# A two-layer tower on one core: new queue orders, and constant matmuls in the last row's stages

## The chip, the core and the metric

One core of a Trainium2 chip runs the whole program. Its engines are PE (TensorE: matmuls, and PEld, its weight loads), DVE (VectorE), ACT (ScalarE), POOL (GpSimd) and SP (SyncE), which issues most DMAs. The metric is the time of one execution on the device in microseconds (us), less is better. A measurement is the median of some executions.

## What is computed

The input is 8 sequences ("rows", `b` = 0 to 7) of 512 token ids. For each token: gather its embedding, geo and visit features from one table, fuse them by two small gelu layers and a layernorm; then layer 0 and layer 1. Cut to what matters, for one row of 512 tokens of 64 features:

```python
h0 = emb + 0.1 * token_features                      # stage T
h1 = h0 + attention(layernorm(h0))                   # stage A: 4 heads of 16
h2 = h1 + shared_ffn(x2) + moe_top2(x2)              # stage B: x2 = layernorm(h1), 8 experts, 256 wide
s  = x3 + mamba(x3)                                  # stage C: x3 = layernorm(h2), 128 channels, 16 states
y  = layernorm(s); y = layernorm(y + ffn(y))         # stage D
h3 = h2 + y
h4 = h3 + moe_top2(layernorm(h3))                    # stage D: 8 experts, 128 wide
```

Mamba's core is a scan over the 512 tokens, `h = exp(dt*A)*h + dt*B*x`, for 128x16 channel states, made as 16 groups of 128 partitions. All is computed in float32, with attention's products split into bf16 parts.

## The kernel before

A row's 512 tokens lie as two halves of 256 beside each other, 64 features of each on 64 of the 128 partitions, so most tiles are 128x256. The rows run through the stages T, A, B, C and D as in a pipeline; E is ScalarE's and SP's part of C (the decays `exp(dt*A)`, steps `decay_k`). The steps of a stage are listed in `STAGES` (L88), with the last row's own forms in `steps_of` (L103). There, experts of stage D use two PSUM pairs in turn, so that `up1_e` stands ahead of `down1_(e-1)`.

What each engine does next is written out by hand: `ORDER` (L117) holds for each engine one string, whose letters say of which stage the next piece is. `turns` (L335) takes for each letter the next piece of that stage, row after row. A step is cut into pieces where it has a `yield`. Engines run their queues in order and wait on semaphores (`sem`, counted by `PER`, L56), so the order decides what stands behind a wait, and only the semaphores decide the time. PE's string has 976 pieces, ACT's 712, DVE's 1184, POOL's 336, SP's 304.

ScalarE holds one set of function tables at a time. `table` (L508) loads a set where it differs from the one loaded last (recorded as L510): gelu for T, B and D, exp for A and the decays E, silu for C.

The scan (stage C): SP spreads `dt` and `dt*x` from memory into `dA` and `dX` (rings of four, L389 and L396); ACT makes the decay (L640); DVE multiplies (L930) and scans (L943); POOL multiplies by C (L488); PE sums groups of four (`ysum`, L1279). Ahead of it stand a layernorm (`ln3a`, `ln3b`, `ln3c`), `inproj` (L1256), `xproj` (L1264, L1265) and `dtproj` (L1269); behind it `yout` (L1286).

A layernorm is three steps on PE with other engines between them: `ln_a` centres (L1020, one 128x128 matmul on 256 columns), ACT squares, `ln_b` sums (L1029), DVE and POOL make the reciprocal root (L712, L453), `ln_c` spreads it (L1040), DVE multiplies (L724). Stage D is `ln4`, `fc1` (two chunks, L1299), `fc2` (L1305), `ln5`, `ln6`, `logit1` (L1185), the router on DVE, `mask1` (a transpose, L1215, and two groups that spread the mask, L1192, each copied by ACT), and per expert `up1` (L1315), gelu on ACT (L658), `down1` (L1324), times mask on DVE (L984), sum on POOL (L496); then `turn` (L1331) and the store.

PSUM has eight banks: T0 and D0 (`pTD`), A0, A1, B0, B1, C0, C1. In the last row stage D uses pTD, pA and pB, stage C pC and A0. Every matmul goes through `mm` (L1003). A matmul in f32 is recorded as two. `LAST` (L100) is row 7.

Of the kernel before, what the change touches and what calls it, by code (L numbers as in the profile page):

```python
# [99 lines left out]
LAST = NB - 1  # L100


def steps_of(stage, row):  # L103
# [5 lines left out]
    if stage == "D" and row == LAST:  # L109
# [14 lines left out]
        "BTBAADACABDCTDBAATBADBTADBTDABTDBATDATDAAAADTAADBDABAAAAAAAADAADBADBADADBDABDDBDCCBDCCDBDCBDBDAABDCA"
        "BDCAADBAADBACTDBTDCTDBTABADACBDTCDBAATBAADABTDTBDABDTBADATDTAADAATADAADABABAAAAAADAAADBADBADDBDABDAD"
        "BDCCBDCDBCDBDCBDBDCBADACADBAADBACABDAADBADACAADABDBADBADBADBADBDCDACDAADAADADAAABDBDADADAADABDBDAAAA"
        "ADABDBADBABDBDCCBDCCBDCBDBDBDCBDCBDBCDBBDCBDBBBDBDBBDBBDBBDCBDCBBDBDBDBBDDBDDDDDDDDDDDDDDDDCCDCCDCDC"
        "DCDCDCDDDDCDCDDDDDDDDDDDDCDDDCDDDDCDDDCDDCDDDDDDDDDDDDDDDDDDDDDDDDDDDDDDDDDD"
# [1300 lines left out]
```

## Time and profile before

| what | us |
|---|---|
| median of three runs | 993.34 |
| lowest and highest of them | 981.33, 994.13 |
| the profiled execution's own time | 986.68 |
| its span, first to last instruction | 984.9 |
| mean granted clock of TensorE, of full speed | 0.826 |
| row 7's last stage, from its first L1020 at 923.93 to the end | 61.0 |

The profile is of one execution. Engines' times are busy times; a wait is idle time. The granted clock is the share of TensorE's pulses that the chip lets through: 1.00 is 2.4 GHz, 0.50 is 1.2 GHz. In the timeline a row is a group of like instructions (x4: four), with its start, its length from first start to last end, and in brackets the engine's idle time before it and who ended it. The end of a matmul is modelled and holds a tail in which the next one can already run.

### The profile page before, as it was taken

How to read it: one execution, taken by the hardware profiler on the slowest of the kernel's cores; microseconds unless marked ns; L12 is line 12 of the kernel's file. 1: busy time of each engine (PE TensorE's matmuls, PEld its weight loads, DVE VectorE, ACT ScalarE, POOL GpSimd, SP SyncE). 2: the span in 40 equal slices, each digit the busy share in tenths (PEclk: the TensorE clock that was granted, in tenths of full speed). 3: DMA queues.
4: the chain of work that ended last, by engine and by line, in shares of the span. 5: the costliest groups of instructions: out<-in, count | busy, mean ns of one | idle time of the engine just before them, and what ended most of it. 6: DMA issues, size and time to landing. Idle time of an engine off the chain costs nothing.

```text
span 984.9 us, 13886 instructions
## 1 busy us (share of the span) xinstructions
PE 748.1 (76%) x4992; PEld 369.3 (37%) x5010; DVE 632.8 (64%) x1420; ACT 594.7 (60%) x903; POOL 404.5 (41%) x372
## 2 busy tenths in 40 slices
PE   3478987876986899789967997798769855755656
PEld 1234533431641355245423453344235421321232
DVE  3152643696587866996788678866695478369321
ACT  1116457476567748784978386846784868358312
POOL 5202310246325731673276314651374258128302
PEclk9988988597997899789978996899789965855655
DMA  4110200844119423642373216410750085067000
GB/s 162 27 35 13 62 1 1 200 121 104 46 37 239 105 55 94 176 108 53 101 183 94 54 59 167 139 49 6 201 162 7 10 214 140 6 165 198 5 1 5
DMA packets 51573, 88.86 MB, mean 90 GB/s; under 512 B 10800, under 2 KB 14384, under 8 KB 51376
## 3 DMA queue, kind: packets, MB, share of 16 engines
q1 hardware_dynamic: 49968, 85.49, 32.6%
q0 software_dynamic: 1536, 2.49, 1.6%
q8 instruction: 39, 0.64, 0.3%
q14 instruction: 30, 0.25, 0.1%
HBM read 79.56 MB, written 8.39 MB: 89 GB/s over the span
## 4 chain that ended last, share of the span: by engine, by line
PE 40%; ACT 25%; DVE 13%; issue 8%; DMA 8%; POOL 5%; SPq 1%; POOLq 0%; DVEq 0%; another core or an unknown queue 0%; ACTq 0%
ACT L510 7%; DMA dA<-d_scr 4%; DVE hst L943 4%; ACT dA L640 4%; PE pB L1239 3%; PE pB L1248 3%; ACT P L574 3%; ACT hid L581 3%; PE pA L1139 2%; PE pC L1279 2%; PE pTD L1324 2%; PE pA L1118 2%; PE pA L1147 2%; PE pTD L1315 2%; PE pTD L1040 2%
## 5 line engine op out<-in xcount | busy, mean ns | idle before, releaser
L488 POOL TENSOR_TENSOR hc<-hst,Cr 128x512 f32<-128x512 f32 x128 | 199.9, 1563 | 93.5 <-DVE hst L943 88.5
L453 POOL TENSOR_TENSOR ln_rs<-ln_ve,neg_half 128x4 f32<-128x4 f32 x56 | 59.6, 1066 | 238.3 <-DVE ln_ve L712 198.9
L943 DVE TENSOR_TENSOR_SCAN hst<-dA,pC 128x512 f32<-128x512 f32 x128 | 154.8, 1210 | 3.2 <-POOL hc L488 1.9
L510 ACT ACT_TABLE_LOAD x110 | 141.1, 1283 | 2.7 <-PEq L1423 0.7
L930 DVE TENSOR_TENSOR pC<-dX,Br 128x512 f32<-128x512 f32 x128 | 110.0, 860 | 14.5 <-DMA dX<-d_scr 12.4
L581 ACT ACTIVATE hid<-pB,wts 128x512 f32<-128x512 f32 x128 | 81.0, 684 | 59.7 <-PE pB L1239 59.4
L480 POOL TENSOR_TENSOR acc<-acc,ye 128x256 f32<-128x256 f32 x56 | 44.0, 786 | 144.0 <-DVE ye L887 143.0
L640 ACT ACTIVATE dA<-dA,a_neg 128x512 f32<-128x512 f32 x128 | 88.2, 715 | 21.1 <-DMA dA<-d_scr 20.6
L574 ACT ACTIVATE P<-pA 128x512 f32<-128x512 f32 x118 | 70.3, 596 | 46.2 <-PE pA L1139 42.1
L783 DVE TENSOR_REDUCE nmax<-pA 128x1 f32<-128x512 f32 x128 | 83.5, 684 | 20.3 <-PE pA L1118 19.4
L1248 PE MATMUL pB<-hid,wts 128*64 128x256 f32 x512 | 72.4, 406 | 21.2 <-ACT hid L581 21.1
L1139 PE MATMUL pA<-QS,KS 128*128 128x512 bf16 x100 | 49.1, 491 | 48.3 <-ACT P L574 48.1
L1239 PE MATMUL pB<-x,wts 64*128 64x256 f32 x512 | 77.1, 422 | 8.3 <-DVE ye L887 7.2
L1324 PE MATMUL pTD<-hidb,wts 128*64 128x256 f32 x240 | 48.4, 489 | 29.6 <-ACT hidb L658 23.7
L1315 PE MATMUL pTD<-lnoD,wts 64*128 64x256 f32 x240 | 52.8, 525 | 15.0 <-DVE yeb L984 12.7
L1239 PEld LDWEIGHTS pB<-x,wts 64*128 64x128 f32 x512 | 46.7, 196 | 33.2 <-DVE ye L887 16.0
L658 ACT ACTIVATE hidb<-pTD,wts 128x512 f32<-128x512 f32 x60 | 41.2, 687 | 29.4 <-PE pTD L1315 29.2
L887 DVE SCALAR_TENSOR_TENSOR ye<-pB,wts,mbc 128x256 f32<-128x256 f32 x56 | 26.8, 478 | 38.8 <-PE pB L1248 38.6
L1147 PE MATMUL pA<-P,vsb 128*32 128x512 f32 x256 | 51.4, 910 | 0.0
L1248 PEld LDWEIGHTS pB<-hid,wts 128*64 128x64 f32 x512 | 32.4, 142 | 50.6 <-ACT hid L581 36.3
L1139 PEld LDWEIGHTS pA<-QS,KS 128*128 128x128 bf16 x118 | 12.0, 102 | 102.7 <-ACT P L574 82.9
L1118 PE MATMUL pA<-KS,QS 96*128 96x512 bf16 x128 | 46.7, 416 | 4.8 <-DMA KS<-qk_scr 2.4
(249 smaller groups left out, 1313.7 us busy)
## 6 DMA issues: line engine op xcount, KB each, us to landing
dA<-d_scr SPq DMA_DIRECT2D x128, 256.0 KB, 3.9
dX<-d_scr SPq DMA_DIRECT2D x128, 256.0 KB, 4.4
d_scr<-hc SPq DMA_DIRECT2D x16, 256.0 KB, 2.0
wts<-in_weights SPq DMA_DIRECT2D x1, 3240.0 KB, 10.4
qk_scr<-P SPq DMA_DIRECT2D x16, 192.0 KB, 2.8
KS<-qk_scr SPq DMA_DIRECT2D x48, 64.0 KB
...
```

Of the source, the lines that this page charges most:

```text
L488: g.tensor_tensor(hc[:, k, :], hst[:, k % 2, :], Cr[:, :], ALU.mult).then_inc(sem["hc_ready"], 1)
L510: nc.scalar.preload_act_table_set(name)
L574: act(P[:, k % 8, :], score_banks(b)[k % len(score_banks(b))], ACT.Exp, scale=DH ** -0.5).then_inc(sem["exp_done"], 1)
L581: act(hid_of(b, e)[:, ch, :].rearrange("p (x c) -> p x c", x=2), expert_pairs(b)[e % len(expert_pairs(b))][:, :, HALF * ch:HALF * ch + HAL ...
L640: act(dA[:, k % RA, :], dA[:, k % RA, :], ACT.Exp, scale=a_neg[:, k:k + 1]).then_inc(sem["da_ready"], 1)
L783: v.tensor_reduce(nmax[:, 2 * n + i:2 * n + i + 1], pA[:, i, :], AX.X, ALU.max, negate=True).then_inc(sem["max_done"], 1)
L930: tt(pC[:, k % 2, :], dX[:, k % RX, :], Br[:, :], ALU.mult).then_inc(sem["dbu_ready"], 1)
L943: v.tensor_tensor_scan(hst[:, k % 2, :], dA[:, k % RA, :], pC[:, k % 2, :], 0.0, ALU.mult, ALU.add).then_inc(sem["scanned"], 1)
L1139: mm(ring[k % len(ring)], KS[:, h, 128 * kt:128 * kt + 128], QS[:, h, :], start=True, stop=True).then_inc(sem["s2_done"], 1)
L1239: last = mm(bank[:, x_, HALF * ch:HALF * ch + HALF], w("w1_0", half(x_), (at, at + 128)), x2[half(x_), :], start=True, stop=True)
L1248: last = mm(bank[half(x_), 0, 0:HALF], w("w2_0", cols=(64 * (2 * e + ch), 64 * (2 * e + ch) + 64)), hid_of(b, e)[:, ch, HALF * x_:HALF * x ...
L1315: last = mm(pair[:, x_, 0:HALF], w("w1_1", half(x_), (128 * e, 128 * e + 128)), x6[half(x_), :], start=True, stop=True)
```

## The change

Two things. The five strings of `ORDER` are replaced by others: the same letters in another order, for all engines and from the first row to the last. And a new function `spare` (behind `logit1`) issues, for row 7 alone, one f32 matmul of the identity (128x128) on the first 256 columns of a weight, into half a PSUM bank that nobody reads: B0 in stage C, C0 in stage D. It waits for nothing and nothing waits for it. It stands behind each of the three steps of `ln3`, `ln4`, `ln5` and `ln6`, behind `inproj`, `xproj`, `dtproj` and `yout`, both chunks of `fc1`, `fc2`, `logit1`, the three pieces of `mask1`, and each `up1` and `down1`: 39 in all.

Of the strings one line each is shown, ScalarE's that holds the scans of rows 6 and 7, and SP's first; the rest is changed in like manner.

```diff
--- before
+++ after
@@ ORDER
     "PE": (
...
     "Activation": (
...
-        "DBBBCBBDBDBBDCDBBCCCCDBBBDDEEEEDDDEDEEDEEDEEDEEDEEDEDCDCDDDCDCCCCDDDEEEDEDDEDEEEDEEDEEEDEEDEDDDDDDDD"
+        "BBBDBBCBDBBDCDBCCDBCCBDBBDDEDEDDEEEDEEEDEEEDEEDEEDEDDCDCDDDCDCCCCDDDEDEDDEEDEEEDEEEDEEEDEEDEDDDDDDDD"
...
     "DVE": (
...
     "Pool": (
...
     "SP": (
-        "AAAAACCCAEEEECCCCCCECECECECECECECECECECEEAACCCEEEECCCCCCECECECECECECECECECECEEAADCCCEEEECCCCCCECECEC"
+        "AAAAAACCCEEEECCCCCCECECECECECECECECECECEEAACCCEEECCCCECCECECECECECECECECECECEEAADCCCEEEECCCCCCECECEC"
...
@@ -1018,6 +1018,8 @@
                         pe.wait_ge(sem["out_ready"], nth("out_ready", b, 0))
                     pe.wait_ge(sem[ready], nth(ready, b, k))
                     mm(bank[:, 0:HALF], centre[:, :], x(b), start=True, stop=True).then_inc(sem[side + "_centred"], 1)
+                    if j >= 3:
+                        spare(b, B0 if j == 3 else C0)
                 return fn
 
             def ln_b(j):
@@ -1028,6 +1030,8 @@
                     for c in range(2):
                         last = mm(bank[:, HALF + 2 * c:HALF + 2 * c + 2], ln_sq[:, n, 128 * c:128 * c + 128], halfmean[:, :], start=True, stop=True)
                     last.then_inc(sem[side + "_var"], 1)
+                    if j >= 3:
+                        spare(b, B0 if j == 3 else C0)
                 return fn
 
             def ln_c(j):
@@ -1040,6 +1044,8 @@
                             last = mm(bank[half(x_), HALF + 128 * c:HALF + 128 * c + 128],
                                       ln_rs[:, n, 2 * c + x_:2 * c + x_ + 1].to_broadcast([128, 64]), ident[:, :], start=True, stop=True)
                     last.then_inc(sem[side + "_bc"], 1)
+                    if j >= 3:
+                        spare(b, B0 if j == 3 else C0)
                 return fn
 
             def tok(b):
@@ -1184,6 +1190,11 @@
                     for x_ in range(2):
                         last = mm(pTD[:, x_, E * t:E * t + E], x6[half(x_), 128 * t:128 * t + 128], w("wr1", half(x_)), start=True, stop=True)
                 last.then_inc(sem["lg1_done"], 1)
+                spare(b, C0)
+
+            def spare(b, bank):
+                if b == LAST:
+                    mm(bank[:, HALF:S], ident[:, :], w("w1_0", cols=(0, HALF)), start=True, stop=True)
 
             def mask_bc(n, e, out_):
 
@@ -1213,6 +1224,7 @@
                     pe.wait_ge(sem["gelu1"], nth("gelu1", b, 1))
                 pe.wait_ge(sem["mp1"], nth("mp1", b))
                 nc.tensor.transpose(pair[0:96, 0, 0:64].bitcast(bf16), mk3[:, 1, :, :].rearrange("p i t -> p (i t)"), identb[:, :]).then_inc(sem["mt1_done"], 1)
+                spare(b, C0)
                 yield
                 pe.wait_ge(sem["mt1_in"], nth("mt1_in", b))
                 for i in range(2):
@@ -1222,6 +1234,7 @@
                     for e in range(4):
                         last = mask_bc(1, 4 * i + e, pair[:, e // 2, HALF * (e % 2):HALF * (e % 2) + HALF])
                     last.then_inc(sem["mbc1_done"], 1)
+                    spare(b, C0)
 
             def up0(b, e):
                 pairs = expert_pairs(b)
@@ -1255,6 +1268,7 @@
                     for x_ in range(2):
                         last = mm(pC[:, x_, HALF * i:HALF * i + HALF], w(name, half(x_)), x3[half(x_), :], start=True, stop=True)
                 last.then_inc(sem["in_done"], 1)
+                spare(b, B0)
 
             def xproj(b):
                 pe.wait_ge(sem["sz_ready"], nth("sz_ready", b))
@@ -1263,10 +1277,12 @@
                     pe.wait_ge(sem["step_in"], 1)
                 mm(pC[:, 0, :], w_step[:, :], u[:, :], start=True, stop=True).then_inc(sem["dtp_done"], 1)
                 mm(pC[:, 1, :], w("w_xb"), u[:, :], start=True, stop=True).then_inc(sem["xb_done"], 1)
+                spare(b, B0)
 
             def dtproj(b):
                 pe.wait_ge(sem["br_ready"], nth("br_ready", b))
                 mm(pC[:, 1, :], w("w_xc"), u[:, :], start=True, stop=True).then_inc(sem["xc_done"], 1)
+                spare(b, B0)
 
             def ysum(b):
                 if y_bank(b) is C0:
@@ -1285,6 +1301,7 @@
                 for x_ in range(2):
                     last = mm(pC[half(x_), 1, 0:HALF], w("w_out"), ybuf[:, HALF * x_:HALF * x_ + HALF], start=True, stop=True)
                 last.then_inc(sem["out_done"], 1)
+                spare(b, C0)
 
             def fc1(b):
                 for ch in range(2):
@@ -1297,6 +1314,7 @@
                     else:
                         pe.wait_ge(sem["yln"], nth("yln", b))
                     mm(fc_banks(b)[ch % len(fc_banks(b))], w("fc1", cols=(128 * ch, 128 * ch + 128)), ylz[:, :, :], start=True, stop=True).then_inc(sem["fc1_done"], 1)
+                    spare(b, C0)
 
             def fc2(b):
                 pe.wait_ge(sem["fc1_act"], nth("fc1_act", b))
@@ -1304,6 +1322,7 @@
                     for x_ in range(2):
                         last = mm(pD[half(x_), 0, 0:HALF], w("fc2", cols=(64 * ch, 64 * ch + 64)), hidb[:, ch, HALF * x_:HALF * x_ + HALF], start=(ch == 0), stop=(ch == 1))
                 last.then_inc(sem["fc2_done"], 1)
+                spare(b, C0)
 
             def up1(b, e):
                 pair, n = moe_pair(b, e), 2 if b == LAST else 1
@@ -1314,6 +1333,7 @@
                 for x_ in range(2):
                     last = mm(pair[:, x_, 0:HALF], w("w1_1", half(x_), (128 * e, 128 * e + 128)), x6[half(x_), :], start=True, stop=True)
                 last.then_inc(sem["hid1_done"], 1)
+                spare(b, C0)
 
             def down1(b, e):
                 pe.wait_ge(sem["gelu1"], nth("gelu1", b, e + 1))
@@ -1323,6 +1343,7 @@
                 for x_ in range(2):
                     last = mm(pair[half(x_), 1, 0:HALF], w("w2_1", cols=(64 * e, 64 * e + 64)), hidb[:, e % 2, HALF * x_:HALF * x_ + HALF], start=True, stop=True)
                 last.then_inc(sem["w2_1_done"], 1)
+                spare(b, C0)
 
             def turn(b):
```

## Rows read from the trace of the kernel before

**Rows 1.** The page: PE's busy time, and its granted clock in forty slices.

```profile
PE 748.1 (76%) x4992; PEld 369.3 (37%) x5010; DVE 632.8 (64%) x1420; ACT 594.7 (60%) x903; POOL 404.5 (41%) x372
...
PEclk9988988597997899789978996899789965855655
```

**Rows 2.** The page: the chain that ended last, by engine and by line.

```profile
PE 40%; ACT 25%; DVE 13%; issue 8%; DMA 8%; POOL 5%; SPq 1%; POOLq 0%; DVEq 0%; another core or an unknown queue 0%; ACTq 0%
ACT L510 7%; DMA dA<-d_scr 4%; DVE hst L943 4%; ACT dA L640 4%; PE pB L1239 3%; PE pB L1248 3%; ACT P L574 3%; ACT hid L581 3%; PE pA L1139 2%; PE pC L1279 2%; PE pTD L1324 2%; PE pA L1118 2%; PE pA L1147 2%; PE pTD L1315 2%; PE pTD L1040 2%
```

**Rows 3.** Windows: length, busy us (count) of PE, PEld, DVE, ACT, POOL; clock, DMA.

```profile
804.00:832.00 28.00, 13.86 (x48) 4.59 (x48) 25.34 (x29) 27.03 (x30) 23.70 (x18) 0.50 0.68 181
842.00:860.00 18.00, 13.00 (x56) 6.57 (x56) 6.31 (x14) 6.88 (x13) 2.00 (x2) 0.85 0.04 8
909.00:912.50 3.50, 3.37 (x14) 1.00 (x16) 3.43 (x5) 3.45 (x5) 3.06 (x4) 0.50 0.17 61
...
919.50:922.80 3.30, 1.55 (x13) 0.55 (x11) 2.07 (x4) 0.69 (x1) 0.72 (x1) 1.00 0.00 0
922.90:984.90 62.00, 37.98 (x163) 18.09 (x163) 12.43 (x51) 11.85 (x21) 8.81 (x11) 0.50 0.02 5
962.00:979.00 17.00, 13.76 (x50) 5.10 (x52) 2.72 (x7) 4.12 (x6) 4.34 (x6) 0.50 0.00 0
```

**Rows 4.** Timeline of PE, 922 to 985: start us, length us, what.

```profile
923.93 1.22 PE L1020 MATMUL pTD<-sres,centre 128*128 128x256 f32 x2 [0.52 <-DVE outs L991]
...
925.90 1.02 PE L1029 MATMUL pTD<-halfmean,ln_sq 128*128 128x2 f32 x4 [0.75 <-ACT ln_sq L528]
...
928.27 1.12 PE L1040 MATMUL pTD<-ident,ln_rs 128*64 128x128 f32 x8 [1.35 <-POOL ln_rs L453]
...
930.79 3.78 PE L1299 MATMUL pTD<-xz,wts 128*128 128x512 f32 x4 [1.40 <-DVE xz L959]
...
935.35 1.98 PE L1305 MATMUL pTD<-hidb,wts 128*64 128x256 f32 x8 [0.78 <-ACT hidb L648]
...
956.65 0.34 PE L1215 MATMUL pB<-identb,mk 128*96 128x128 bf16 x1 [1.09 <-DVE mk L872]
957.35 1.06 PE L1192 MATMUL pB<-mt,sel_m 128*64 128x128 bf16 x16 [0.36 <-ACT mt L602]
...
962.31 1.23 PE L1315 MATMUL pTD<-lnoD,wts 64*128 64x256 f32 x4 [0.85 <-DVE yeb L984]
963.46 1.12 PE L1324 MATMUL pA<-hidb,wts 128*64 128x256 f32 x4
965.17 1.23 PE L1315 MATMUL pA<-lnoD,wts 64*128 64x256 f32 x4 [0.59 <-DVE yeb L984]
```

**Rows 5.** Timeline of PE, 838 to 880, at the full clock.

```profile
842.46 0.70 PE L1020 MATMUL pC<-h,centre 128*128 128x256 f32 x2 [0.21 <-DVE sres L955]
843.00 0.59 PE L1020 MATMUL pTD<-sres,centre 128*128 128x256 f32 x2
...
844.46 0.61 PE L1029 MATMUL pTD<-halfmean,ln_sq 128*128 128x2 f32 x4
...
846.85 0.66 PE L1040 MATMUL pTD<-ident,ln_rs 128*64 128x128 f32 x8 [0.32 <-POOL ln_rs L453]
...
852.90 1.09 PE L1305 MATMUL pTD<-hidb,wts 128*64 128x256 f32 x8 [0.78 <-ACT hidb L648]
```

**Rows 6.** Timeline of PE, two earlier stretches at the full clock.

```profile
443.83 0.65 PE L1324 MATMUL pTD<-hidb,wts 128*64 128x256 f32 x4
...
764.82 0.64 PE L1192 MATMUL pB<-mt,sel_m 128*64 128x128 bf16 x16 [0.36 <-ACT mt L594]
...
766.06 1.12 PE L1299 MATMUL pTD<-xz,wts 128*128 128x512 f32 x2 [0.60 <-DVE xz L959]
```

**Rows 7.** Groups by line, ACT: the table loads.

```profile
L510 ACT ACT_TABLE_LOAD x110 | 141.1, 1283 | 2.7 <-PEq L1423 0.7
```

**Rows 8.** Waits, whole span: us in total, times, longest.

```profile
PE pTD L1053 <- DMA rows<-in_table,ids_c: 19.1, 4, 11.7
```

More of the change, by code:

```diff
@@ L124 @@
[L124 to L128, printed above, removed]
+        "TTTTTTTTTTTTATTTTAATAATAATAATAAAAAAAATATAAATAATAAAAAAAAAAAAAAATATATABABTBTBBBTBBBTBTBTAABAABAABAABAB"
@@ new lines @@
+        "AABABAATBAATBBATBBABAAAAAATAABATACATCAAACACAAAAACACTABABTBTBTBTBBBTBTBAATBAABAATAAAAABAAAABABBABABAA"
+        "AAAAAATABTABTAAAAAAAAABTABABATBABCCCBCTBCTDBCDBCBDCTBDCBDABDABATDBADAABADABACDABDCBADATAATABABABTABD"
+        "ADAAAAAAAABDADABDAADADAAAAADADBADBADBDCCDCBDCADBCDBDCBDCDBDBCBDCDBTDBAATBDAACDAABCABAATDABDBAATAADBA"
+        "DBATDBADBTDABTDATBAAAAAAATABATABAATAAAAAAABABABTCCDCBDCADBDCBDBCDCBDBDBDCBDCDBDBADABDAABDAABDABDCADA"
+        "ACDBADABATDAATDTBDATBDATDBTDATBDTBDBTDAADAADADAAADABABATAAATAAAATADBDABABDADADBDBCDCCDCBDBDBDCBDCDBC"
@@ L129 @@
+        "DBDCBDCDBADABDABAAACADAABCDBDATDAATDAATBDATBDTADTBDADTBTDABTDABDAADAATATAAABABATAADADAAAAABDDBADBADA"
+        "DBABCCDCCDBDCBDCBDCDBDCBDABDCDBAADBDAABDBADCDBCDBAADADBADBAADAABADBADBDABDDAADAADADAAAAABDADABDAADAD"
+        "AAAAADDBDABDAADDBDCCDCBDCBDCDBCDBCDBBCDBDBBDBCDBDBBDBBDBCBDCBDBBDBDBDBBDDBDDDDDDDDDDDDDDDDCCDCCDDCDC"
+        "DCDCDCDDDDCDCDDDDDDDDDDDDDCDDCDDDDCDDCDDCDDDDDDDDDDDDDDDDDDDDDDDDDDDDDDDDDDD"
     ),
     "Activation": (
-        "TTTTTTAAATTTTTTAAAAAAAAAAAAAAAAAAAAAAAAATTTABATATBBBBBTBBBBBBTBBAATACAAAAAACAAAAAAAAAAATAAAAACTCCTCA"
@@ L137 @@
-        "DBBBCBBDBDBBDCDBBCCCCDBBBDDEEEEDDDEDEEDEEDEEDEEDEEDEDCDCDDDCDCCCCDDDEEEDEDDEDEEEDEEDEEEDEEDEDDDDDDDD"
+        "TTTTTTAAATTTTTAATAAAAAAAAAAAAAAAAAAAAAAATTBAATABBBTBTBBBBBBTBBAAAAAAAAAAAABTAAAAACAAAAAACAACTCCTBAAA"
+        "TTBBBBBTBCCBBBAAAEAAEAEAAEAAAAAABTAEAAEEAEAAAEAAAEAEBTEEEBTEEBAAABTTDCBBDCBDBDBDBCBCDCCCTBBAAAEEAAEA"
+        "AAAAAEAAADDBAEDAAEDAEDAAEAEEAAAEAEDBEEEDEBDDBADAABDCDBBCDTBCBCCBDBTDCCDBTDBAADBTATEAAEEAEAAAAAAEAAEB"
+        "AEAAETAEAAEAAAEAAEEBEEEBDBDDAADBDACDBBDCDBBDBBDCDBCCDCCTBDTTBAADTDTBDADEEEAAEAAAADAAEAAAEBAEAAEAEAAT"
@@ new lines @@
+        "ABDCCADDAAACCCAACBAAAAATABTTTDDDDDCCCCCCCCCDDDDDDCBCCCCCCDCCCCCCCCACDCACCBCACDCCBDADCCABADCAABDCBBDB"
+        "BCCBBDBBBBBBBCBCCDAAACTDDAAAAAAACAAAAABCCACAADACAABCDAAAAADDDBTADCBDDCCCCTCCCCCCCTTTTBCCCCCCCCCCCCCA"
+        "CCACBCATCACCBTTTDDDDDDDDDDDCCBAACBAADCBBBBDBBBBBBCCBBBBDCCDCAAACDAAAAAABDAAADAAACBADAACACDCCTCAAABDA"
+        "AAADDATCBCDTBTDCCDDDCCCDCCCCDDCBTTTCCCCTCCCCCCCTTADDDDDBCCACDDDDDDCACACBCCDBCAATDAACBBCBBDBBBCBBBBDB"
+        "BBCDCCDCCCDABAAACAAAAAADAAABCDCCAACDAAATDDACBCAAATAAADABCDCATDDDBTCCDCTTDDTCCCCCCCCCTBCCTTCCDDDDDCCC"
@@ L164 @@
+        "ECECECECECECECEEAADCCCEEECCCCECCECECECECECECECECECECEEAADCCCEEECCCCECCECECECECECECECECECECEEAADCCCEE"
+        "ECCCCECCECECECECECECECECECECEEDCCCEECCCCEECCECECECECECECECECECECEEDCCCEECCCCEECCECECECECECECECECECEC"
         "EEDD"
```

41 lines of the change are left out of this document (13 added, 28 removed).

## The prediction

> **What bounds the kernel now.** I read the page first: PE is busy 76% of the span, no engine more, and its clock line shows full speed or nearly so in most slices but 5 to 8 tenths in the last fifth [rows 1]. No engine bounds the whole kernel; the chain that ended last is made of PE 40%, ACT 25% and DVE 13%, and 7% of it are ScalarE's table loads [rows 2]. So I read stretches. From 922.9 us to the end only row 7's last stage is left: 62.00 us at a granted clock of 0.50, the lower of the two levels (1.2 GHz), with DVE, ACT and POOL busy a fifth of it or less [rows 3]. The timeline shows one dependent chain there: each PE group ends, another engine reads it, PE starts the next. In the scan of row 6 (804 to 832 us) ScalarE is the bound, 27.03 of 28.00 us [rows 3]. Its string alternates there between decays (exp tables) and row 5's expert gelus, with a table load at each change [rows 7].
>
> **Part 1, spare matmuls.** Each is one f32 matmul of 128x128 on 256 columns. Its kin is L1020. At the full clock two such groups stand back to back, 842.46 and 843.00 [rows 5]: 0.54 us for one more group ahead of the next. At the lower clock the nearest distance from a group of 256 columns to the group behind it is 962.31 to 963.46 [rows 4]: at most 1.15 us. From below a spare costs nothing, where PE waits longer than that anyway. There are 39: six in row 7's stage C (three in the layernorm, in_proj, x_proj, C projection), 33 behind its output projection and in stage D.
>
> What covers them in stage D. Behind a layernorm's groups PE idles 0.75, 1.35 and 1.40 us before the next [rows 4], and a group's busy time includes a tail in which the next can already enter; these nine cost nothing at either clock. Behind fc2, yout and the last down they cost nothing. Between the two fc1 chunks, and between up and the down of the expert before, there is no gap: the spare lies in the chain there. Behind logit1, up1_0 and up1_1 the spares push the transposing matmul of mask1, which now has 1.09 us of idle time before it [rows 4]. If all of them run at the lower clock, three spares of up to 1.15 less that idle and the tails push it some 1.5 us. Behind the transpose and the second mask group they cost up to 0.9 and 0.95 us at the lower clock, and next to nothing at the full one.
>
> What the full clock gives, lower [rows 4] against full [rows 5, 6]:
> - a layernorm: 1.22 to 0.70, 1.02 to 0.61, 1.12 to 0.66, so 1.4 us, three times 4.2;
> - fc1: 3.78 for both chunks. At full clock 1.12 each, the second entering 0.1 before the first ends, and one spare 0.54 between: 2.7, so 1.1 less;
> - fc2: 1.98 to 1.09, 0.9 less;
> - the two mask groups: 1.06 to 0.64 each, 0.8 less;
> - the expert loop. Now 2.86 us each (962.31 to 965.17): up 1.15 to the down behind it, down 1.12, then 0.59 for the DVE step. With spares at full clock: up 0.54, spare 0.54, down 0.65, 0.59, that is 2.32. Five rounds give 2.7, the last pass 0.3 (one expert more). The spare behind down ends about when DVE's step does. At the lower clock with spares: up to 1.15 more per round, 6.9 over six.
>
> logit1 and the last turn are small and left out. All at full clock: 4.2+1.1+0.9+0.8+2.7+0.3 = 10.0 us less. All at the lower clock: 1.15+1.5+0.9+0.95+6.9 = 11.4 us more. The sign hangs on the clock.
>
> **Does the clock come?** Ahead of the rise at 912.6 PE was busy 3.37 of 3.50 us; in the expert loop, 962 to 979, it is busy 13.76 of 17.00 us and stays at 0.50 [rows 3]. The loop as it is doesn't gain the clock; with the spares its gaps of 0.59 us are filled, and up, spare, down, spare is unbroken work at the lower clock. fc1 with its two spares is over 5 us unbroken, logit1 to up1_1 with spares about as long. I expect the full clock from one of these. To keep it takes less: 919.5 to 922.8 ran at 1.00 with PE busy 1.55 of 3.30, after which it fell [rows 3]. A layernorm at full clock has 0.70+0.61+0.66 us of groups, and 3x0.54 of spares on top; that is more work than the stretch that lost the clock had, but not so much more that I trust it through two layernorms in a row. So: first layernorm half at full clock (0.7), fc1 partly (0.4 more), fc2 full (0.9), second layernorm full (1.4), third half (0.7), transposing matmul pushed 0.5, masks full (0.8), loop 2.8. Sum: -0.7+0.4-0.9-1.4-0.7+0.5-0.8-2.8 = **-6.4 us**.
>
> The Trainium skill, "TensorE: Matmul & The Clock Gate", section "Why this matters for your kernels", makes it a matter of not leaving PE idle for long between bursts. By that alone the last stage now, with gaps of 1.4 us at most in the rows shown, should run at full clock, which the 0.50 of its 62 us contradicts; with spares it would give the whole 10.0, and that is the first rival below.
>
> **The six spares in stage C.** From 842 to 860 the clock is 0.85 [rows 3]. PE is busy 13.00 of 18.00 us, with row 6's fc1 queued behind in_proj and its spare. The two or three spares in the way cost 0.54 each; what they keep of the clock (a layernorm 1.4, part of in_proj and C projection) is as much. I take 0, bounds -2 and +3. The scans that follow are paced by DMA and ScalarE; no spare stands in ysum or row 6's experts.
>
> **Part 2, the order.** All five engines' queues are permuted, none of their instructions is added, and only table loads change in number. Followed along ScalarE's string, a load stands wherever the set changes: 110 before, as profiled [rows 7], and 106 after. One load is 1.283 us, and 7% of 984.9, about 69 of 141.1 us, lies on the chain [rows 2]: half. Four fewer give 4 x 1.283 x 0.49 = **-2.5 us**, bounds 0 and -5.1. This is plausible by place: in the ScalarE-bound scan of row 6 the new string runs decays 5 to 10 in threes instead of twos, so one round of two loads goes. PE's queue carries the other risk: row b's token stage must end before its qkv. Counted in pieces of PE's string the slack for rows 5, 6 and 7 falls from 30, 30 and 33 to 8, 12 and 23; a piece is worth about 1 us (984.9/976). PE now waits up to 11.7 us for gathered rows [rows 8]. Bounds for order beyond the loads: +25 if such lateness hits three rows, -15 if waits of the same size go.
>
> **Sum.** -6.4+0-2.5 = -8.9 us. The profiled execution took 986.68 (span 984.9): 977.8. It stands 6.7 under the median 993.34 of runs from 981.33 to 994.13. Profiled run and the three average 988.9; less 8.9 I forecast **980**.
>
> **Rivals.**
> - Full clock in all of the last stage: for it, the spare groups double PE's work in the gaps; against it, the fall at 922.8 after 3.3 us with short groups. 988.9-10.0-2.5 = 976.
> - The spares never bring the clock and lie in the chain: speaks for it that 13.76 of 17.00 stayed at 0.50; against it, with spares no gap is left. Place: expert loop and fc1. 988.9+11.4+1.1-2.5 = 999, slower than before. It decides if the granted clock stays 0.50 through the loop.
> - The order makes a token stage late: the slack above speaks for it, that gathers are issued ahead against it. 10 to 25 us: 990 to 1005, centre 996.
> - The order shortens waits of rows 1 to 6 by 10 or more: with ScalarE busy only 594.7 us there is room. 970 or less.
>
> **How the numbers follow.** Forecast 0.45, full clock 0.15, never 0.10, late token stage 0.15, better order 0.15. A measurement tells about 2% here: under 973.5 is faster, over 1013 slower. Faster: all of the better order, a part of the first two: 0.27. Slower: the far end of the late stage and of the never case with scatter: 0.09. Same 0.64. Range 958 to 1000: it takes in both clock bounds and most of the order's, and leaves out some 2 in 10.
>
> **What would show it.** Windows of the last stage: granted clock 1.00 in the expert loop, rounds of about 2.3 us in place of 2.86, and the stretch from row 7's first L1020 to the end about 55 us in place of 61. ACT L510 x106. Row 6's and 7's scans no longer, and no new wait of PE for gathered rows or of row 5 to 7's qkv for the token layernorm. I am wrong if rounds are 3.3 us or more, or if the part before 922 us moves by more than 10 us.

## The result, and the profile after

| | before | after |
|---|---|---|
| median of the runs | 993.34 (981.33 to 994.13) | 953.49 (951.88 to 962.45) |
| profiled execution: its time / span | 986.68 / 984.9 | 953.49 / 951.7 |
| mean granted clock | 0.826 | 0.871 |
| row 7's first L1020 starts at | 923.93 | 897.34 |
| from there to the end | 61.0 | 54.4 |

The ratio is 0.9665, 95% interval 0.9605 to 0.9725: faster, by more than the forecast 980 and outside its range (958 to 1000). Of the 33.2 us between the spans, 6.6 lie in the last stage and 26.6 ahead of it. The changed kernel run again:

> The changed kernel itself, for a comparison on one chip. If its first measurement stands: 950 to 957, ratio 0.960 to 0.972. If the spares are worth the same 7 us on the new strings as in the last stage's rows, and the rest of their 14 us was luck of three runs: 958 to 962.

Measured: 955.81 (952.22 to 959.77), ratio 0.968 (0.964 to 0.9719). The first result stands.

The page after, PE and its clock, the chain by engine and by line (before: [rows 1, 2]):

```profile
PE 744.1 (78%) x5071; PEld 369.4 (39%) x5088; DVE 640.1 (67%) x1420; ACT 590.2 (62%) x899; POOL 408.6 (43%) x372
...
PEclk9988989979997799789988998799779975965599
...
PE 46%; ACT 24%; DVE 14%; DMA 7%; issue 6%; POOL 3%; SPq 0%; POOLq 0%; another core or an unknown queue 0%; DVEq 0%; ACTq 0%
ACT L510 7%; PE pB L1261 5%; DMA dA<-d_scr 5%; PE pB L1252 5%; ACT hid L581 4%; ACT dA L640 3%; DVE hst L943 3%; PE pC L1295 3%; PE pTD L1334 3%; ACT P L574 2%; PE pTD L1344 2%; DVE nmax L783 2%; PE pA L1145 2%; PE pA L1124 2%; PE pTD L1044 2%
```

PE is as busy as before in us, in a shorter span. The clock line ends in 5 5 9 9 where it ended in 5 6 5 5: the last stage now runs at full clock but for its beginning. In the middle the digits are like those of before.

Windows of the last stage after (before: the row 922.90:984.90 of [rows 3]):

```profile
897.30:951.70 54.40, 44.50 (x225) 22.47 (x225) 12.02 (x50) 11.85 (x21) 8.82 (x11) 0.88 0.03 6
...
900.00:905.00 5.00, 4.46 (x14) 2.18 (x14) 1.25 (x3) 0.00 (x0) 1.02 (x1) 0.50 0.01 3
905.00:910.00 5.00, 4.79 (x15) 2.16 (x14) 0.00 (x0) 1.37 (x2) 0.00 (x0) 0.66 0.00 0
910.00:951.70 41.70, 32.76 (x191) 16.24 (x189) 10.61 (x46) 9.82 (x17) 7.81 (x10) 0.97 0.02 4
930.00:940.00 10.00, 10.00 (x50) 4.38 (x52) 1.93 (x4) 3.08 (x5) 2.90 (x4) 1.00 0.01 2
```

The clock is 0.50 until some way behind 905 and 0.97 from 910 on. In the expert loop, 930 to 940, PE is busy all of 10.00 us. Timeline of PE after (before: [rows 4]; L1020, L1031 and L1044 are the layernorm's three groups, L1316 fc1, L1323 fc2, L1226 and L1203 the masks, L1197 the spare):

```profile
897.34 0.70 PE L1020 MATMUL pTD<-sres,centre 128*128 128x256 f32 x2 [0.52 <-DVE outs L991]
...
898.78 1.01 PE L1031 MATMUL pTD<-halfmean,ln_sq 128*128 128x2 f32 x4 [0.18 <-ACT ln_sq L528]
...
901.15 1.12 PE L1044 MATMUL pTD<-ident,ln_rs 128*64 128x128 f32 x8 [0.29 <-POOL ln_rs L453]
...
903.67 2.07 PE L1316 MATMUL pTD<-xz,wts 128*128 128x512 f32 x2 [0.25 <-DVE xz L959]
905.53 1.06 PE L1197 MATMUL pC<-wts,ident 128*128 128x256 f32 x2
906.39 1.91 PE L1316 MATMUL pTD<-xz,wts 128*128 128x512 f32 x2
...
909.08 1.08 PE L1323 MATMUL pTD<-hidb,wts 128*64 128x256 f32 x8 [0.21 <-ACT hidb L648]
...
911.69 0.70 PE L1020 MATMUL pTD<-ff,centre 128*128 128x256 f32 x2 [0.90 <-DVE ff L966]
...
913.14 0.61 PE L1031 MATMUL pTD<-halfmean,ln_sq 128*128 128x2 f32 x4 [0.32 <-ACT ln_sq L528]
...
915.09 0.66 PE L1044 MATMUL pTD<-ident,ln_rs 128*64 128x128 f32 x8 [0.80 <-POOL ln_rs L453]
...
926.29 0.26 PE L1226 MATMUL pB<-identb,mk 128*96 128x128 bf16 x1 [0.32 <-DVE mk L872]
...
928.72 0.64 PE L1203 MATMUL pB<-mt,sel_m 128*64 128x128 bf16 x16 [0.49 <-ACT mbc L606]
```

The first layernorm begins at full clock (0.70) and loses it (1.01, 1.12); fc1 is at the lower clock (2.07 to the spare, 1.91); the second layernorm has 0.70, 0.61, 0.66, as [rows 5], and so has the third. The critical chain in the loop, as start, length, what:

```profile
936.21 0.66 PE pTD L1334 x4
936.87 0.63 PE pC L1197 x2
937.50 0.58 PE pA L1344 x4
938.08 0.63 PE pC L1197 x2
```

One expert takes 2.50 us (0.66+0.63+0.58+0.63), before 2.86, forecast 2.32. Both spares of a round stand in the chain: PE never waits for DVE's step any more.

The two rows of the forecast's other checks, table loads and gathered rows (before: [rows 7, 8]):

```profile
L510 ACT ACT_TABLE_LOAD x106 | 136.0, 1283 | 2.6 <-PEq L1444 0.7
```

```profile
PE pTD L1059 <- DMA rows<-in_table,ids_c: 18.0, 3, 11.5
```

106 loads, as followed from the string. PE's wait for gathered rows is what it was. Row 6's scan takes 36 us (798 to 834) before and 36 after (773 to 809): no longer, and no shorter. So the 26.6 us lie somewhere else.

### The profile page after: what moved, and what is told of

The parts are those of the page before. It is cut to its first block, busy times and chain, and to the rows that moved or that the text cites. A ratio compares the mean times of both kernels' runs of the same rounds, so it can differ in the third digit from the quotient of the medians.

```text
span 951.7 us, 14039 instructions
## 1 busy us (share of the span) xinstructions
PE 744.1 (78%) x5071; PEld 369.4 (39%) x5088; DVE 640.1 (67%) x1420; ACT 590.2 (62%) x899; POOL 408.6 (43%) x372
## 4 chain that ended last, share of the span: by engine, by line
PE 46%; ACT 24%; DVE 14%; DMA 7%; issue 6%; POOL 3%; SPq 0%; POOLq 0%; another core or an unknown queue 0%; DVEq 0%; ACTq 0%
ACT L510 7%; PE pB L1261 5%; DMA dA<-d_scr 5%; PE pB L1252 5%; ACT hid L581 4%; ACT dA L640 3%; DVE hst L943 3%; PE pC L1295 3%; PE pTD L1334 3%; ACT P L574 2%; PE pTD L1344 2%; DVE nmax L783 2%; PE pA L1145 2%; PE pA L1124 2%; PE pTD L1044 2%
## 5 line engine op out<-in xcount | busy, mean ns | idle before, releaser
L488 POOL TENSOR_TENSOR hc<-hst,Cr 128x512 f32<-128x512 f32 x128 | 203.1, 1589 | 81.9 <-DVE hst L943 77.0
L943 DVE TENSOR_TENSOR_SCAN hst<-dA,pC 128x512 f32<-128x512 f32 x128 | 154.8, 1212 | 5.0 <-ACT dA L640 2.9
L510 ACT ACT_TABLE_LOAD x106 | 136.0, 1283 | 2.6 <-PEq L1444 0.7
L930 DVE TENSOR_TENSOR pC<-dX,Br 128x512 f32<-128x512 f32 x128 | 106.1, 830 | 10.2 <-DMA dX<-d_scr 7.3
L1261 PE MATMUL pB<-hid,wts 128*64 128x256 f32 x512 | 79.7, 438 | 23.2 <-ACT hid L581 22.8
L1344 PE MATMUL pTD<-hidb,wts 128*64 128x256 f32 x240 | 46.1, 468 | 22.2 <-ACT hidb L658 19.1
L1334 PE MATMUL pTD<-lnoD,wts 64*128 64x256 f32 x240 | 50.2, 501 | 16.9 <-DVE yeb L984 16.0
L496 POOL TENSOR_TENSOR accb<-accb,yeb 128x256 f32<-128x256 f32 x48 | 39.1, 814 | 55.7 <-DVE yeb L984 55.5
L1261 PEld LDWEIGHTS pB<-hid,wts 128*64 128x64 f32 x512 | 34.6, 150 | 58.2 <-ACT hid L581 36.5
L984 DVE SCALAR_TENSOR_TENSOR yeb<-pTD,wts,mbc 128x256 f32<-128x256 f32 x60 | 28.7, 479 | 34.5 <-PE pTD L1344 34.4
```

What stands on the lines that cost most here:

```text
L488: g.tensor_tensor(hc[:, k, :], hst[:, k % 2, :], Cr[:, :], ALU.mult).then_inc(sem["hc_ready"], 1)
L510: nc.scalar.preload_act_table_set(name)
L930: tt(pC[:, k % 2, :], dX[:, k % RX, :], Br[:, :], ALU.mult).then_inc(sem["dbu_ready"], 1)
L943: v.tensor_tensor_scan(hst[:, k % 2, :], dA[:, k % RA, :], pC[:, k % 2, :], 0.0, ALU.mult, ALU.add).then_inc(sem["scanned"], 1)
L1261: last = mm(bank[half(x_), 0, 0:HALF], w("w2_0", cols=(64 * (2 * e + ch), 64 * (2 * e + ch) + 64)), hid_of(b, e)[:, ch, HALF * x_:HALF * x ...
L1334: last = mm(pair[:, x_, 0:HALF], w("w1_1", half(x_), (128 * e, 128 * e + 128)), x6[half(x_), :], start=True, stop=True)
```

## Experiments

Each median stands beside runs of the kernel before on the same chip. Of the strings the diffs show a line.

### The two parts apart

`order_only`: the kernel before with the new strings, no spare.

```diff
-        "TTTTTTTTTTTTATTTTAATAATAATAATAAATAAAAATATAAATAAAAAAAAAAAAAAAATATATATATABTBTBTBBBTBBBBTBTAABBAATBAABB"
+        "TTTTTTTTTTTTATTTTAATAATAATAATAAAAAAAATATAAATAATAAAAAAAAAAAAAAATATATABABTBTBBBTBBBTBTBTAABAABAABAABAB"
...
```

> The new strings alone, without the spare matmuls. Theory 1 (the order carries the gain): about 26 us under the kernel before, with row 6's turn near 896 us in the trace as after the whole change, and the last stage, from row 7's first L1020 to the end, back at 61 us. Rival (the spares carry it, and the earlier landmarks came with them): within 5 us of the kernel before. My prediction had the order at 2.5 us.

Measured: 967.11 against 991.19, ratio 0.9772 (0.9717 to 0.9826). `spares_only`: the changed kernel with the five strings of before.

> The 39 spare matmuls with the strings of before. Theory 1: 6 to 8 us under the kernel before, the last stage 54 to 55 us, everything ahead of row 7 unchanged within 1 us. Rival: 25 us or more under it.

Measured: 987.43 against 991.19, ratio 0.9957 (0.9929 to 0.9984).

From row 7's first L1020 to the end `order_only` takes 61.0 us (904.00 to 965.0), as before, and `spares_only` 55.8 (931.16 to 987.0). The spares give 5.2 us there on the old strings and 6.6 on the new; the order gives 22.6 us by the ratio (24.1 by the medians), all ahead of the last stage. By the medians `spares_only` is 3.8 us under the kernel before, less than the 6 to 8 expected. In its profiled execution row 7's first L1020 comes 7.2 us later than before, but the lag is 5 us already at row 3's scan, ahead of any spare: that much is scatter between executions. Outside the last stage the ratios leave 2.4 to 4.0 us between `order_only` and the changed kernel, within the intervals, and the profiled executions 3.8 and 6.7; whether spares have a part in them is not shown.

### Where in the order

Hybrids: each of the five strings is one set's up to a row's `yout`, and behind that what is left, in the relative order of the other set. `new_then_old` and `old_then_new` are cut at row 2's `yout` (PE's strings behind 460 and 468 pieces), `old_to_row1` at row 1's (346), `new_to_row5` at row 5's (828). The first line of PE's that changes in `old_to_row1`, whose 46th piece is the last of the old order:

```diff
-        "ADAAADADADAAAAAAAAAAAAADBADBABADBDACBDCCBCDBDCBDBDBDCAABDACADABADABCTDBTDACTDBTBAADACBDTCDBAATBAADAB"
+        "ADAAADADADAAAAAAAAAAAAADBADBABADBDACBDCCBCDBDCBDBDBDCBDCDBDBCBDCDBTDBAATBDAACDAABCABAATDABDBAATAADBA"
...
```

> No spares; the new strings up to row 2's output projection (yout), the old relative order of all that is left behind it. If the order's gain sits in the first rows: 15 to 25 us under the kernel before. If it is made in rows 3 to 6: under 8 us.

> No spares; the old strings up to row 2's output projection, the new relative order of all that is left behind it. If the gain sits in the first rows: 0 to 10 us under the kernel before. If it is spread evenly: about 15. If it is made in rows 3 to 6: over 20.

> No spares; old strings up to row 1's output projection, new relative order of all behind it. If what counts is the order from row 2 on, and the place of the seam made old_then_new slow: 20 us or more under the kernel before. If the new order's gain is made in rows 0 and 1, where its trace is first ahead: within 5 us of the kernel before.

> No spares; new strings up to row 5's output projection, old relative order behind it. If the gain is made evenly in rows 2 to 6: 10 to 14 us under the kernel before. If it is all made by row 5: 20 or more. If only the last rows matter: under 5.

Measured: `new_then_old` 990.42, ratio 0.998 (0.9943 to 1.0018); `old_then_new` 990.83, 1.0007 (0.9971 to 1.0042); `old_to_row1` 976.08, 0.9887 (0.9816 to 0.9958); `new_to_row5` 964.81, 0.978 (0.9711 to 0.9849).

The last alone rules out the place that the forecast had named: with the old strings from row 6's scan on, the whole gain is there. `old_to_row1`, 13 us under the kernel before, lies between its two theories. The rest is read from the trace by the start of L943 (first scan step) in each row, with the steps from row to row, and by the end of the last L955, the sum behind row 7's output projection:

```
                 start of row 0's ... row 7's scan       steps 0-1 ... 6-7              end of last L955
before           192 304 395 494 597 704 798 880   112  91  99 103 107  94  82   922
spares_only      194 306 397 499 602 710 807 888   112  92 101 103 109  97  81   930
old_to_row1      194 305 399 498 597 694 789 870   111  94  99 100  97  95  80   913
old_then_new     195 304 396 508 607 702 797 876   109  92 112  99  95  95  79   918
new_then_old     204 292 385 494 597 706 798 877    88  93 109 103 108  93   79  920
new_to_row5      204 290 384 484 582 678 777 858    86  94 100  98  96  99   82  902
order_only       206 294 387 486 585 683 779 858    88  94  99  99  98  96   79  901
```

Two places differ. The new strings start row 0's scan 14 us later and the step behind it is 24 us shorter: 10 gained. Then the steps 3-4 and 4-5 take 99 and 98 in place of 103 and 107: 13 gained. Each comes with the strings that hold there, in every program. `old_to_row1` misses the first and has the second. The two cut at row 2's yout have one of the gains each and lose it at the seam (steps 2-3 of 109 and 112 against 99): an order is made to fit what was done ahead of it. Executions of the same strings differ by some 5 us in such a step (4-5 is 107 and 109 in the two with the old strings; with the new ones it is 98 here and 95, 96 and 100 in the changed kernel, `after_again` and `fewer`), so these differences are clear and smaller ones are not.

What fills these steps, windows of before and then of `order_only` (columns: length; busy us and count of PE, PEld, DVE, ACT, POOL; clock; DMA):

```profile
192.00:237.00 45.00, 29.76 (x163) 12.87 (x168) 40.68 (x52) 29.00 (x42) 26.88 (x20) 0.80 0.54 142
237.00:304.00 67.00, 58.12 (x463) 31.35 (x457) 39.95 (x134) 42.70 (x72) 17.57 (x20) 0.95 0.25 62
...
395.00:441.00 46.00, 35.25 (x253) 17.20 (x253) 44.73 (x79) 36.54 (x52) 34.21 (x28) 0.78 0.55 146
441.00:494.00 53.00, 50.19 (x376) 26.91 (x373) 36.51 (x99) 35.68 (x60) 14.67 (x17) 1.00 0.29 75
...
597.00:645.00 48.00, 37.01 (x265) 16.49 (x266) 43.71 (x75) 36.18 (x52) 31.13 (x24) 0.77 0.47 132
645.00:704.00 59.00, 50.62 (x360) 25.15 (x358) 36.70 (x122) 36.24 (x61) 13.49 (x15) 0.94 0.26 66
```

```profile
206.00:242.00 36.00, 26.18 (x188) 11.93 (x193) 32.89 (x40) 31.08 (x44) 27.56 (x18) 0.86 0.72 185
242.00:294.00 52.00, 47.44 (x345) 26.68 (x338) 38.97 (x121) 32.62 (x54) 15.60 (x18) 0.93 0.29 77
...
387.00:422.00 35.00, 24.59 (x161) 10.48 (x160) 33.73 (x43) 28.27 (x43) 27.64 (x19) 0.80 0.74 180
422.00:486.00 64.00, 59.76 (x474) 32.33 (x474) 43.20 (x130) 41.69 (x68) 21.53 (x26) 1.00 0.31 76
...
585.00:631.00 46.00, 34.65 (x245) 16.45 (x249) 39.25 (x75) 35.27 (x56) 28.93 (x22) 0.77 0.50 127
631.00:683.00 52.00, 46.96 (x345) 23.77 (x338) 37.96 (x97) 35.40 (x53) 14.91 (x18) 0.98 0.31 79
```

Each pair is a scan, of row 0, 2 or 4, and the stretch from its end to the next scan. In a scan DVE is busy 85% of the time or more and PE 66 to 77%, at a clock of 0.77 to 0.86. Between scans PE is the busiest: 58.12 of 67.00, 50.62 of 59.00 us.

The new strings have moved row 2's attention forward. Its exps run from 201 to 224 us, while row 0's scan runs from 206 to 242; before they ran from 220 to 248, against a scan from 192 to 237. So 188 matmuls stand beside that scan and 345 behind it, before 163 and 463. The 93 that are missing from this step stand in the head ahead of it (949 matmuls for 857), which is 14 us longer. Behind row 4's scan 345 are left in place of 360, and the clock is 0.98 and not 0.94: 46.96 us of PE in place of 50.62, and 5.0 us without PE in place of 8.4.

A count of matmuls behind a scan does not set a step by itself, though. Behind row 2's scan the new strings leave 474 matmuls in place of 376 and take 64 us for 53, but the scan ahead of them takes 35 for 46: the step is 99 us with both. Behind row 5's scan the stretch is 6 us shorter (51 for 57) and the scan 8 us longer (45 for 37).

Over the whole span the stretches between scans sum to 392 us before and 373 with the new strings, the scans to 331 and 314, the head to 192 and 206, what follows row 7's scan to 70 and 72. So nearly half of what is gained in the middle is gained inside the scans. Of the 20 us between the two spans 5 are busy time of PE (748.1 to 743.2, at a mean clock of 0.826 and 0.839) and 15 its idle time.

### What the order's gain hangs on

Four pairs, each with one resource made light under the strings of before (`_old`) and the new ones (`_new`), without spares. If the gain hangs on that resource, the distance inside the pair shrinks from 24.1 us. What a kernel doesn't write keeps a constant set at the start (`halfdma`, `halfpool`) or what stood there.

```diff
@@ noload
-                table("gelu_and_others")
+                exps()
...
-                act(u[:, :], cv[:, 1, :], ACT.Silu, bias=w("conv_b")).then_inc(sem["u_ready"], 1)
+                act(u[:, :], cv[:, 1, :], ACT.Identity, bias=w("conv_b")).then_inc(sem["u_ready"], 1)
@@ halfdma
-                sp_.dma_start(dA[:, k % RA, :], spread(0, k)).then_inc(sem[f"dt_in{k % RA}"], 16)
+                sp_.dma_start(dA[:, k % RA, 0:HALF], spread(0, k)[:, :, 0:HALF]).then_inc(sem[f"dt_in{k % RA}"], 16)
...
@@ halfpe
+            def wid(b):
+                return 128 if b else HALF
...
-                        last = mm(bank[:, x_, HALF * ch:HALF * ch + HALF], w("w1_0", half(x_), (at, at + 128)), x2[half(x_), :], start=True, stop=True)
+                        last = mm(bank[:, x_, HALF * ch:HALF * ch + wid(b)], w("w1_0", half(x_), (at, at + 128)), x2[half(x_), 0:wid(b)], start=True, stop=True)
...
@@ halfpool
-                g.tensor_tensor(hc[:, k, :], hst[:, k % 2, :], Cr[:, :], ALU.mult).then_inc(sem["hc_ready"], 1)
+                g.tensor_tensor(hc[:, k, 0:HALF], hst[:, k % 2, 0:HALF], Cr[:, 0:HALF], ALU.mult).then_inc(sem["hc_ready"], 1)
```

> Strings of before, every gelu, silu and tanh of ScalarE replaced by an identity, so that one table load is left of 110; the gelus, silus and the router's tanh are left out of what is computed. Half of the loads' 141 us lay on the chain, so 30 to 70 us under the kernel before. What counts is the distance to noload_new.

> The same with the new strings, no spares. Theory 1 (the new strings gain by where they place table switches, not by their number): the distance to noload_old is 12 us or less, where with loads it is 23 to 24. Rival (the gain has nothing to do with ScalarE's switches): 20 us or more.

> Strings of before; the 256 spreads of dt and dt*x for the scans move half the columns, so the scans' second halves are computed from constants. 10 to 20 us under the kernel before. What counts is the distance to halfdma_new.

> The same with the new strings, no spares. If the new strings gain by spreading the scans' DMA and what waits for it: the distance to halfdma_old is 12 us or less. If not: 20 us or more, as without this edit.

> Strings of before, no spares. The up and down matmuls of layer 0's experts run on 128 of 256 columns for rows 1 to 7 (the rest of each tile keeps stale values): about 70 us of TensorE's busy time go. Chain reading (40% of the chain is TensorE, these two lines 6%): 30 to 60 us less than before, 930 to 960. If another engine closes in at once: 975 or more.

> The same with the new strings. Theory that the new order gains by keeping TensorE fed (less waiting of the engine on most of the chain): with a lighter TensorE the distance to halfpe_old falls from 24 to 12 us or less. Theory that the gain is a better merge of all queues, which hangs on no one engine: the distance stays 18 to 30 us.

> Strings of before, no spares. GpSimd's multiply of the scan (L488) takes 256 of 512 columns: about 100 of its 203 us go. The chain has 5% GpSimd, about 49 us; if half of that is this line's or stands behind it in the queue: 965 to 980. If GpSimd only waits for others: 985 or more.

> The same with the new strings. Theory that the new order gains at GpSimd (its share of the chain fell by about 20 us, as layernorms' reciprocal roots stand behind scan multiplies in its queue): the distance to halfpool_old falls from 24 to 10 us or less. Theory that the gain hangs on no one engine: the distance stays 18 to 30 us.

| pair | old: us, ratio (interval) | new: us, ratio (interval) | distance, us |
|---|---|---|---|
| plain | 991.19 | 967.11, 0.9772 (0.9717 to 0.9826) | 24.1 |
| noload | 973.08, 0.9854 (0.9784 to 0.9924) | 944.6, 0.9583 (0.9511 to 0.9655) | 28.5 |
| halfdma | 980.17, 0.9929 (0.989 to 0.9969) | 963.34, 0.9765 (0.9708 to 0.9821) | 16.8 |
| halfpe | 994.81, 1.0036 (1.0001 to 1.0071) | 964.49, 0.9702 (0.9665 to 0.9739) | 30.3 |
| halfpool | 990.88, 1.0001 (0.9969 to 1.0032) | 968.42, 0.9745 (0.9705 to 0.9785) | 22.5 |

No pair closes. The smallest distance, with light transfers, is 1.6% of the time against 2.3% without, with intervals that overlap: that a third of the gain hangs on the transfers is not shown. Table loads, GpSimd's multiply and the experts' matmuls don't carry it. Of the steps from scan to scan, 4-5 is 105 or 106 us in all four `_old` kernels and 93 to 100 in all four `_new` ones.

What the light kernels give by themselves is as telling. Half of the spread columns gone: 6 us (986.33 to 980.17), where 10 to 20 were expected. 109 of 110 table loads gone: 13 us (986.33 to 973.08), where 7% of the chain, 69 us, was theirs. 67 of POOL's 404.5 busy us gone (337.0 left): nothing, where POOL had 5% of the chain. And half of the experts' columns gone: nothing, for which the page of `halfpe_old` has part of the reason, with its groups and one window of it, 341 to 403, between row 1's scan and row 2's:

```profile
PE 725.5 (73%) x4992; PEld 366.4 (37%) x5010; DVE 631.7 (64%) x1420; ACT 594.7 (60%) x903; POOL 404.8 (41%) x372
...
PEclk9988898586976679679996996699779975865655
```

```profile
L1242 PE MATMUL pB<-x,wts 64*128 64x128 f32 (+1 forms) x512 | 53.9, 335 | 9.5 <-DVE ye L887 7.7 <-ACT mbc L598 1.0 <-DVE lg L824 0.6
...
L1251 PE MATMUL pB<-hid,wts 128*64 128x128 f32 (+1 forms) x512 | 50.5, 325 | 20.4 <-ACT hid L581 19.9
```

```profile
341.00:403.00 62.00, 54.78 (x403) 30.29 (x401) 40.49 (x104) 38.80 (x65) 15.61 (x18) 0.88 0.25 64
```

```profile
340.00:395.00 55.00, 51.54 (x395) 28.07 (x392) 37.50 (x101) 37.67 (x64) 14.83 (x17) 1.00 0.27 72
```

The last fence is the same stretch of the kernel before. There 395 matmuls take 55 us at a clock of 1.00; with fewer columns in many of them 403 take 62 us at 0.88. Over the whole span PE's busy time falls by 22.6 us only (748.1 to 725.5), though the two groups have lost 45 (77.1+72.4 before, 53.9+50.5 now): the other matmuls have become slower. The mean clock is 0.789, before 0.826 (and 0.773 in `halfpe_new`); in all ten executions of `halfpe_old` it is 0.764 to 0.789, in the 19 of the kernel before beside them 0.821 to 0.839. So the slower matmuls took back half of what the columns had saved. The other half came back as idle time of PE (264.1 us in place of 236.8), and why is not shown.

### The spares

`fewer`: the second spare of a round and the one between fc1's chunks go, since both stand in the chain.

```diff
@@ fc1
-                    spare(b, C0)
+                    if ch:
+                        spare(b, C0)
@@ up1
-                spare(b, C0)
+                if e < 2:
+                    spare(b, C0)
```

> The whole change, less the spares behind up1_2 to up1_7 and the one between the two fc1 chunks. Theory 1 (once the clock is up, a spare in front of a ready group costs its 0.63 us, and one spare per expert is enough to keep the clock): expert rounds of about 1.85 us in place of 2.50, clock 1.00 through the loop, 4 to 5 us under the whole change. Rival (the second spare is what keeps the clock): the granted clock falls to 0.50 in the loop and the rounds return to 2.9 us or more, 2 to 4 us over the whole change.

Measured: 956.4, ratio 0.9669 (0.9605 to 0.9733), level with the changed kernel (its two ratios are 0.9665 and 0.968), where 4 to 5 us less were expected. The loop is faster, 3.75 us for two experts (944.58 to 948.33), 1.87 each, at full clock: one spare a round holds it. But the profiled execution, the slowest of its four, has this window, from the third layernorm to up1_1:

```profile
929.00:937.00 8.00, 8.00 (x28) 4.30 (x26) 3.87 (x30) 1.58 (x3) 0.00 (x0) 0.50 0.00 1
```

8.00 us without a gap at 0.50. The clock had fallen once more and took that long to return, and spares of 1.15 us stood in the chain meanwhile.

`fewer_row6`: the same, with spares in row 6's stage D and behind its `yout` too, but none behind its `up1`, into B0, which lies idle there.

```diff
-                if b == LAST:
-                    mm(bank[:, HALF:S], ident[:, :], w("w1_0", cols=(0, HALF)), start=True, stop=True)
+                if b == LAST - 1 and bank is C0:
+                    bank = B0
+                elif b < LAST:
+                    return
+                mm(bank[:, HALF:S], ident[:, :], w("w1_0", cols=(0, HALF)), start=True, stop=True)
@@ up1
-                if e < 2:
+                if e < 2 and b == LAST:
```

> As fewer, and row 6's stage D gets the same spares (in bank B0). Theory 1 (PE's clock also counts in row 6's stage D, beside row 7's scan): 3 to 6 us under fewer, with a higher granted clock from row 6's layernorms to its turn. Rival (that stretch is paced by ScalarE and DMA alone): within 1.5 us of fewer, or slower by the spares.

Measured: 947.22, ratio 0.9577 (0.9518 to 0.9636), 9 us under `fewer` on the same chip, with intervals that overlap. To compare it with the changed kernel on one chip:

> No second spare in the expert loop and in fc1, and spares in row 6's stage D too. Theory that row 6's stage D gains the full clock by them: 4 to 9 us under after_again, 943 to 951. Rival, that the earlier distance was between calls and not kernels: within 3 us of after_again.

Measured: 946.09 (938.32 to 948.02), ratio 0.9563 (0.952 to 0.9606), `after_again` beside it 0.968 (0.964 to 0.9719): 9.7 us less, the fastest version here. Its page's clock line, and rows of PE in the last stage:

```profile
PEclk9998989989997899799997998789969995885789
```

```profile
894.67 0.70 PE L1020 MATMUL pTD<-sres,centre 128*128 128x256 f32 x2 [0.52 <-DVE outs L991]
...
900.13 3.78 PE L1319 MATMUL pTD<-xz,wts 128*128 128x512 f32 x4 [0.53 <-DVE xz L959]
...
931.06 0.70 PE L1338 MATMUL pTD<-lnoD,wts 64*128 64x256 f32 x4
931.69 0.65 PE L1349 MATMUL pA<-hidb,wts 128*64 128x256 f32 x4
932.27 0.70 PE L1200 MATMUL pC<-wts,ident 128*128 128x256 f32 x2
932.93 0.70 PE L1338 MATMUL pA<-lnoD,wts 64*128 64x256 f32 x4
```

The last stage starts at full clock (0.70), keeps it through the first layernorm (0.61 and 0.66 for its other two groups; the changed kernel has 1.01 and 1.12), loses it at fc1 (3.78) and has it again in the loop, where one spare follows each down. From row 7's first L1020 to the end it takes 49.3 us (894.67 to 944.0), `after_again` 54.3 (900.22 to 954.5): 5.0, of which six rounds of 1.87 for 2.50 are 3.8. Between the two profiled executions another 5.5 lie before that point, but these can't all be row 6's spares: 3.4 are there at the start of row 0's scan (201.4 and 204.8 us) and 2.0 at row 6's, ahead of any spare. The step from row 6's scan to row 7's, where row 6's spares stand, takes 76.7 us here, 80.2 in `after_again`, and 77.1 in the first profile of the changed kernel, which has none of them. Both medians speak for a gain by the spares of row 6; how much it is, and whether in row 6's own stage D or by the clock that row 7's stages find, the traces do not show.

## Why the prediction was wrong

- **Spare matmuls in the last stage: right.** Forecast -6.4, measured -6.6 (6.7 in the second measurement), by the mechanism named: the clock comes on the way and stays. That the sum fits to 0.2 us is partly luck. Stretch by stretch, from the starts of PE's groups before and after:

| from | before | after | difference | forecast |
|---|---|---|---|---|
| first L1020 to fc1 | 6.86 | 6.33 | -0.53 | -0.7 |
| fc1 to second L1020 | 8.07 | 8.02 | -0.05 | -0.5 |
| second to third L1020 | 6.87 | 5.49 | -1.38 | -1.4 |
| third L1020 to logit1 | 6.42 | 5.03 | -1.39 | -0.7 |
| logit1 to first down1 | 8.24 | 7.71 | -0.53 | -0.3 |
| first down1 to the end | 24.51 | 21.78 | -2.73 | -2.8 |

The clock came behind fc1 and not in it, and then held through both layernorms, where the forecast trusted it through one. In the last line five rounds gave 1.8 of the 2.7 forecast for them, the passes ahead of and behind them 0.9 where 0.3 was forecast; and the forecast's own parts sum to 3.0 there, not 2.8. A round was put at 2.32 and is 2.50: each up costs 0.66 for 0.54, the spare behind it 0.63 for 0.54 (two L1020 back to back [rows 5] were the wrong kin, as one that follows another group costs more), down 0.58 for 0.65, and the spare behind down 0.63 where DVE's step had 0.59.
- **By the Trainium skill, "TensorE: Matmul & The Clock Gate", section "Why this matters for your kernels",** the clock drops by long idle gaps between bursts, and continuous work brings it. By the gaps alone the last stage would have been at full clock from the start. The trace doesn't agree: with gaps of 1.53 us (ahead of the second L1020, at 938.86) and less it was 0.50 [rows 3, 4], with spares in them 0.97 from 910 on, and in `halfpe_old` it fell to 0.88 in a stretch of which only columns had been taken out. Nor did continuous work always bring it soon: see the 8.00 us of `fewer`.
- **Spares in stage C at 0: not separated.** Rows 6 and 7 show no loss by them: `spares_only` is 9.1 us behind the kernel before at the start of row 6's scan, 8.7 at row 7's.
- **The order at -2.5: the step that failed.** It measured -22.6 alone, beyond even the bound of -15 for order beyond the loads, and the part ahead of the last stage moved by 26.6 us where the forecast had called itself wrong from 10 on. The forecast took the change of the strings to be worth the loads that it saves; the rest it put at nothing, with bounds from single waits. What the runs show in its place is the merge of the queues: with the old strings from row 6's scan on the gain is still there, with the table loads gone from both kernels it is 28.5 us, and it lies in the steps 0-1, 3-4 and 4-5. The rival "the order shortens waits" had 0.15 and was the true one by its size, and largely by its kind, as PE's idle time fell by 15 us. `order_only` alone has 967.11, inside that rival's "970 or less", and with the spares the time passed the range's low end.
- **Could it have been read from the strings?** Not from a plain count of PE's pieces between one row's `yout` and the next row's `dtproj`, the last piece ahead of its scan. For the steps 0-1 to 5-6 these are 40, 43, 44, 43, 54, 40 before and 41, 33, 42, 32, 34, 32 after, and the stretches 67, 55, 53, 55, 59, 57 us before and 52, 57, 64, 54, 52, 51 in `order_only`. The largest fall is at 4-5, one of the places that paid; at 0-1, which paid most, there is none, and at 1-2 and 3-4 the stretches hardly changed. The forecast had no row that sizes an order, and a bound from the longest single waits was too narrow.
- **Four loads at half their busy time: the size was wrong too.** The share of the chain was taken as what a load is worth, 0.63 us. `noload_old` prices 109 of them at 13.3 us, 0.12 each, so four are worth half a microsecond. The Trainium skill, "ScalarE: Activation LUTs", section "What ACT_TABLE_LOAD costs", gives about 2.66 us for a switch with its drain; the trace has the 1283 ns of it [rows 7], and neither figure tells what a load costs a kernel in which ScalarE is idle 40% of the span.
- **Late token stages: did not come.** The wait for gathered rows is 18.0 us for 19.1, though the slack in pieces fell from 30 to 8: the pieces were cheap where it was cut.

What stays open: which wait inside these steps makes the difference, and so why this order is better. The strings of one engine were not swapped alone, as each queue counts on the others' order; the pairs show only that none of four resources carries it by itself.
